# Slot outputs of a mixture of experts scattered into two rows per token and added at the end, instead of scattered with add into the output

### What does this kernel compute?

```python
router = xf @ Wg
top_logits, idx = jax.lax.top_k(router, K)          # K = 2 of E = 8 experts
probs = jax.nn.softmax(top_logits, axis=-1)
w = jnp.zeros((n, E)).at[jnp.arange(n)[:, None], idx].add(probs)
h = silu(einsum('tc,ech->eth', xf, W1)) * einsum('tc,ech->eth', xf, W2)
y = einsum('eth,ehc,te->tc', h, W3, w)
hs = silu(xf @ Ws1) * (xf @ Ws2)                    # shared expert, 704 hidden
y = y + hs @ Ws3
return h_in + y
```

### What was edited?

The slot outputs go to a new DRAM tensor `y_dram` with two rows per token. The row is 2 x token for the first choice and one more for the second, so no two slots write the same row. The scatter has no add, and no scatter waits for another one; the gating copy still waits for the scatter of slot s-2. When all have landed, both rows of each token are loaded on two queues, and VectorE adds them to `hb` in two steps per tile; `hb` is then stored to the output once. Seven of the nine shared down tiles stay in front of the slot loop; one is put around the last slot's down matmuls and one behind them. GpSimd computes three `w12l` and no `w3l` (before: four and four); VectorE computes the rest.

```diff
@@ sync
-            for i in range(TF):
-                sp_.wait_ge(s_o, i + 1)
-                sp_.dma_start(out2d[i * P:i * P + rows_of(i), :], hb[0:rows_of(i), i, :]).then_inc(out_init, 16)
-                if i == 4:
-
-                    sp_.wait_ge(slot_out, 2 * TF * 16)
-                    for s in range(2):
-                        sp_.dma_start(sl_x[:, s, :], slot_dram[s * P:(s + 1) * P, 0:C]).then_inc(sl_ld[s], 16)
-                    sp_.dma_start(tail[:, :, :], slot_dram[:, C:ROW].rearrange("(s p) c -> p s c", p=P)).then_inc(ld_tail, 16)
+            sp_.wait_ge(slot_out, 2 * TF * 16)
+            for s in range(2):
+                sp_.dma_start(sl_x[:, s, :], slot_dram[s * P:(s + 1) * P, 0:C]).then_inc(sl_ld[s], 16)
+            sp_.dma_start(tail[:, :, :], slot_dram[:, C:ROW].rearrange("(s p) c -> p s c", p=P)).then_inc(ld_tail, 16)
...
-            sp_.wait_ge(out_init, TF * 16)
-            sp_.wait_ge(sl_add, SLOTS * 16)
+            all_scattered(sp_)
+            for i in range(0, TF, 2):
+                load_y(sp_, i)
+            for i in range(TF):
+                sp_.wait_ge(o_r, i + 1)
+                sp_.dma_start(out2d[i * P:i * P + rows_of(i), :], hb[0:rows_of(i), i, :]).then_inc(o_out, 16)
+            sp_.wait_ge(o_out, TF * 16)
@@ helpers
-        POOL12, POOL3 = (0, 1, 2, 3), (4, 5, 6, 7)
+        POOL12 = (0, 1, 2)
+        BEFORE_SLOTS = 7
+        def load_y(q, i):
+            n = rows_of(i)
+            q.dma_start(yb[0:n, i, :], y_dram[2 * P * i:2 * (P * i + n), :].rearrange("(p k) c -> p (k c)", k=2)).then_inc(ld_y[i], 16)
+        def all_scattered(q):
+            for j in range(2):
+                q.wait_ge(y_out[j], 16 * ((SLOTS + 1 - j) // 2))
@@ gpsimd
-            for e in POOL3:
-                low(w3, w3l, w3h, e, E + e)
-            pool.wait_ge(out_init, TF * 16)
             pool.wait_ge(sl_g, 2)
             for s in range(SLOTS):
                 pool.wait_ge(sl_yr, s + 1)
-                if s:
-                    pool.wait_ge(sl_add, 16 * s)
                 pool.indirect_dma_start(
-                    out=out2d, out_offset=bass.IndirectOffsetOnAxis(ap=idx[:, s:s + 1], axis=0),
-                    in_=sl_y[:, s % 2, :], in_offset=None, bounds_check=T - 1, oob_is_err=False,
-                    compute_op=ALU.add).then_inc(sl_add, 16)
-            pool.wait_ge(sl_add, SLOTS * 16)
+                    out=y_dram, out_offset=bass.IndirectOffsetOnAxis(ap=idx[:, s:s + 1], axis=0),
+                    in_=sl_y[:, s % 2, :], in_offset=None, bounds_check=2 * T - 1, oob_is_err=False).then_inc(y_out[s % 2], 16)
@@ scalar
-                    act.wait_ge(sl_add, 16 * (s - 1))
+                    act.wait_ge(y_out[j], 16 * pair)
...
+            all_scattered(act)
+            for i in range(1, TF, 2):
+                load_y(act, i)
@@ vector
-                dve.tensor_copy(idx[:, :], tail[:, :, 0]).then_inc(sl_g, 1)
+                dve.tensor_scalar(twice[:, :], tail[:, :, 0], 2.0, 1.0, ALU.mult, ALU.add).then_inc(sl_d, 1)
+                dve.tensor_tensor(idx[:, :], twice[:, :], own[:, :], ALU.subtract).then_inc(sl_g, 1)
...
+            lows = [(low12, e) for e in range(E) if e not in POOL12] + [(low3, e) for e in range(E)]
+            for i in range(BEFORE_SLOTS):
+                shared_add(i)
+                for low, e in lows[i * len(lows) // (BEFORE_SLOTS - 1):(i + 1) * len(lows) // (BEFORE_SLOTS - 1)]:
                     low(e)
...
+            for i in range(BEFORE_SLOTS, TF):
+                shared_add(i)
+            def combine(i, k):
+                n = rows_of(i)
+                dve.tensor_tensor(hb[0:n, i, :], hb[0:n, i, :], yb[0:n, i, k * C:(k + 1) * C], ALU.add).then_inc((y_a, o_r)[k], 1)
+            for i in range(TF):
+                dve.wait_ge(s_o, i + 1)
+                dve.wait_ge(ld_y[i], 16)
+                combine(i, 0)
+                dve.wait_ge(y_a, i + 1)
+                combine(i, 1)
@@ tensor
+            for i in range(BEFORE_SLOTS):
+                shared_down(i)
+            x_turn(0, 0, 0)
...
-            pe.wait_ge(s_o, TF - 1)
+            pe.wait_ge(s_o, BEFORE_SLOTS)
             x_turn(1, 1, 0)
...
-            pe_body(2 * i + 2, 0, i + 1, turn=False, more=False)
+            h_turn(2 * i + 2, 0)
+            shared_down(BEFORE_SLOTS, 0, KS // 2)
+            down(2 * i + 2, 0, expert(2 * i + 2))
+            shared_down(BEFORE_SLOTS, KS // 2, KS)
+            for n in range(BEFORE_SLOTS + 1, TF):
+                shared_down(n)
```

More of the change, by code:

```diff
@@ L60, in fused_layer @@
     slot_dram = nc.dram_tensor("slot_dram", [SLOTS * P, ROW], F32, kind="Internal").ap()
+    y_dram = nc.dram_tensor("y_dram", [2 * T, C], F32, kind="Internal").ap()
     out2d = out.rearrange("b t c -> (b t) c")
@@ L99, in fused_layer @@
         w3l = nc.alloc_sbuf_tensor_at("w3l", [P, E, KH, C], F32R, offset=e0 + E * KC * 2 * H * 4)
+        yb = nc.alloc_sbuf_tensor_at("yb", [P, TF, 2 * C], F32, offset=e0)
         w30 = e0 + E * KC * 2 * H * 4
@@ L226, in fused_layer @@
         own = place("own", [P, SLOTS])
+        twice = place("twice", [P, SLOTS])
         gate = place("gate", [P, SLOTS])
@@ L249, in fused_layer @@
         mix_out = [sem(f"mix_out{b}") for b in range(B)]
-        slot_out, out_init = sem("slot_out"), sem("out_init")
+        slot_out, o_r, o_out = sem("slot_out"), sem("o_r"), sem("o_out")
         sl_ld = [sem(f"sl_ld{i}") for i in range(2)]
-        sl_add = sem("sl_add")
+        y_out = [sem(f"y_out{i}") for i in range(2)]
+        ld_y = [sem(f"ld_y{i}") for i in range(TF)]
         k_set, k_ready, k_empty, w3_z = sem("k_set"), sem("k_ready"), sem("k_empty"), sem("w3_z")
@@ L278, in fused_layer @@
         s_up, s_sil, s_h, s_dn, s_o = (sem(n) for n in ("s_up", "s_sil", "s_h", "s_dn", "s_o"))
-        sl_tx, sl_xh, sl_xl, sl_a, sl_b, sl_si, sl_hr, sl_th, sl_hh, sl_hl, sl_yp, sl_yr, sl_d, sl_g = (
+        sl_tx, sl_xh, sl_xl, sl_a, sl_b, sl_si, sl_hr, sl_th, sl_hh, sl_hl, sl_yp, sl_yr, sl_d, sl_g, y_a = (
             sem(n) for n in ("sl_tx", "sl_xh", "sl_xl", "sl_a", "sl_b", "sl_si", "sl_hr", "sl_th", "sl_hh", "sl_hl",
-                             "sl_yp", "sl_yr", "sl_d", "sl_g"))
+                             "sl_yp", "sl_yr", "sl_d", "sl_g", "y_a"))
         block = ctx.enter_context(nc.Block())
@@ L743, in h_high, with gated @@
                 act.activation(sl_hTh[:, j, :], ps[:, 4 * j + 2, 0:KH * P], ACT.Copy).then_inc(sl_hh, 1)
-            def gated(s, j, first=False):
+            def gated(s, j, pair, first=False):
                 act.wait_ge(sl_yp, s + 1)
                 if not first:
-                    act.wait_ge(sl_add, 16 * (s - 1))
+                    act.wait_ge(y_out[j], 16 * pair)
                 act.activation(sl_y[:, j, :], ps[:, 4 * j + 3, 0:C], ACT.Copy, scale=gate[:, bass.ds(s, 1)]).then_inc(sl_yr, 1)
@@ L753, in _, with act_body @@
             x_high(1, 1)
-            act.wait_ge(s_dn, TF)
+            act.wait_ge(s_dn, BEFORE_SLOTS)
             act.wait_ge(sl_g, 2)
-            def act_body(s, j, first=False):
+            def act_body(s, j, pair, first=False):
                 h_high(s, j)
@@ L760, in act_body @@
                 silu(s + 1, 1 - j)
-                gated(s, j, first)
+                gated(s, j, pair, first)
             silu(0, 0)
-            act_body(0, 0, True)
-            act_body(1, 1, True)
+            act_body(0, 0, 0, True)
+            act_body(1, 1, 0, True)
             with act.Fori(1, SLOTS // 2 - 1) as i:
-                act_body(2 * i, 0)
-                act_body(2 * i + 1, 1)
-            act_body(SLOTS - 3, 0)
+                act_body(2 * i, 0, i)
+                act_body(2 * i + 1, 1, i)
+            act_body(SLOTS - 3, 0, SLOTS // 2 - 1)
             h_high(SLOTS - 2, 1)
             silu(SLOTS - 1, 0)
-            gated(SLOTS - 2, 1)
+            gated(SLOTS - 2, 1, SLOTS // 2 - 1)
             h_high(SLOTS - 1, 0)
-            gated(SLOTS - 1, 0)
+            gated(SLOTS - 1, 0, SLOTS // 2)
+            all_scattered(act)
+            for i in range(1, TF, 2):
+                load_y(act, i)
         @block.vector
@@ L1107, in gates, with shared_add @@
                 dve.wait_ge(ld_tail, 16)
-                dve.tensor_copy(idx[:, :], tail[:, :, 0]).then_inc(sl_g, 1)
                 dve.tensor_tensor(dg[:, :], tail[:, :, 1], tail[:, :, 2], ALU.subtract).then_inc(sl_d, 1)
                 dve.tensor_tensor(own[:, :], tail[:, :, 3], esl[:, :], ALU.is_equal).then_inc(sl_d, 1)
-                dve.wait_ge(sl_d, 2)
+                dve.tensor_scalar(twice[:, :], tail[:, :, 0], 2.0, 1.0, ALU.mult, ALU.add).then_inc(sl_d, 1)
+                dve.wait_ge(sl_d, 3)
+                dve.tensor_tensor(idx[:, :], twice[:, :], own[:, :], ALU.subtract).then_inc(sl_g, 1)
                 dve.tensor_tensor(dg[:, :], dg[:, :], own[:, :], ALU.mult).then_inc(sl_d, 1)
-                dve.wait_ge(sl_d, 3)
+                dve.wait_ge(sl_d, 4)
```

(40 more changed lines are left out.)

### What did one profiled run look like?

The page is one execution under the profiler, slowest core; times in us unless marked ns, Lnnn a source line. Parts: engine busy times, 40 slices in busy tenths (PEclk is TensorE's granted clock), DMA queues, the critical chain, the costliest instruction groups (busy, mean ns, idle before and its releaser), DMA issues.

```text
span 344.3 us, 5444 instructions
## 1 busy us (share of the span) xinstructions
PE 289.6 (84%) x1731; PEld 256.3 (74%) x1732; DVE 166.4 (48%) x379; ACT 131.5 (38%) x250; POOL 103.9 (30%) x104
## 2 busy tenths in 40 slices
PE   3269899998999984899799999699897989889930
PEld 2258799998888672799699776499886878778820
DVE  0256766577565736753756568733233333322310
ACT  3023465696073305245442850035323333332310
POOL 9305000062000200005616779012233333323441
PEclk9999999999899968799999999879999999999985
DMA  6973139947404544920001335213333223342100
GB/s 181 198 242 129 39 105 365 394 160 257 46 20 63 177 59 70 272 72 0 2 1 46 126 127 104 70 36 63 61 60 58 50 47 56 56 61 39 12 0 0
DMA packets 47348, 33.78 MB, mean 98 GB/s; under 512 B 25230, under 2 KB 44606, under 8 KB 47314
## 3 DMA queue, kind: packets, MB, share of 16 engines
q1 hardware_dynamic: 41162, 23.18, 24.9%
q0 software_dynamic: 5680, 8.79, 12.2%
q10 hardware_dynamic: 488, 1.57, 1.7%
HBM read 22.71 MB, written 12.42 MB: 102 GB/s over the span
## 4 chain that ended last, share of the span: by engine, by line
PE 44%; DMA 34%; DVE 8%; ACT 6%; issue 5%; ACTq 1%; SPq 1%; POOL 0%; POOLq 0%; DVEq 0%
DMA out_dram<-sl_y,idx 25%; PE ps L1403 9%; PE ps L1258 6%; PE ps L1248 5%; PE ps L1471 5%; DMA xst<-in_x_dram 5%; PE ps L1214 4%; ACT sl_y L749 3%; DVE w3l L1016 3%; DMA mix_dram<-ogt 2%; PE ps L1485 2%; PE ps L1338 2%; DMA xs<-mix_dram 2%; PE ps L1279 1%; PE ps L1278 1%
## 5 line engine op out<-in xcount | busy, mean ns | idle before, releaser
L549 POOL DMA_INDIRECT out_dram<-sl_y,idx x25 | 39.0, 1559 | 83.3 <-ACT sl_y L749 74.8
L1132 DVE TENSOR_TENSOR sl_hTl<-ps,sl_hTh 128x384 fp32r<-128x384 f32 x25 | 13.9, 558 | 68.3 <-ACT sl_hTh L743 68.3
L749 ACT ACTIVATE sl_y<-ps,gate 128x256 f32<-128x256 f32 x25 | 11.9, 475 | 69.0 <-DMA out_dram<-sl_y,idx 61.8
L1485 PE MATMUL ps<-w12h,sl_xTh 128*128 x100 | 35.3, 353 | 0.0
L1485 PE MATMUL ps<-w12l,sl_xTh 128*128 x100 | 33.4, 334 | 0.0
L1485 PE MATMUL ps<-w12h,sl_xTl 128*128 x100 | 33.3, 333 | 0.0
L525 POOL TENSOR_TENSOR w12l<-w,w12h 128x1408 fp32r<-128x1408 f32 x4 | 12.8, 3230 | 55.8 <-ACT w12h L679 55.8
L1503 PE MATMUL ps<-w3h,sl_hTh 128*128 x75 | 22.9, 305 | 7.7 <-DVE sl_hTl L1132 7.5
L1403 PE MATMUL ps<-x2Th,ws12h 128*128 128x384 f32 (+1 forms) x72 | 24.8, 345 | 2.7 <-DVE hsT L1006 2.7
L1471 PE MATMUL ps<-ws,hsT 128*128 128x256 f32 (+3 forms) x108 | 26.7, 394 | 0.0
L1471 PEld LDWEIGHTS ps<-ws,hsT 128*128 128x128 f32 (+3 forms) x108 | 18.8, 186 | 7.3 <-issue 5.3
(11 more groups left out here) (231 smaller groups left out, 725.8 us busy)
## 6 DMA issues: line engine op xcount, KB each, us to landing
w<-in_L_ffn_W_dram SPq DMA_DIRECT2D x16, 352.0 KB, 8.4
slot_dram<-empty POOLq DMA_DIRECT2D x1, 3250.0 KB, 12.9
sl_x<-slot_dram SPq DMA_DIRECT2D x25, 128.0 KB, 2.0
w<-in_L_ffn_W_dram SPq DMA_DIRECT2D x8, 256.0 KB, 4.4
ws<-in_L_ffn_Ws_dram SPq DMA_DIRECT2D x2, 704.0 KB, 5.6
hb<-h_dram SPq DMA_DIRECT2D x1, 1024.0 KB
xs<-mix_dram SPq DMA_DIRECT2D x8, 128.0 KB, 2.1
out_dram<-hb SPq DMA_DIRECT2D x8, 128.0 KB
```

Source lines behind the costliest of these rows:

```text
L549: pool.indirect_dma_start(out=out2d, out_offset=bass.IndirectOffsetOnAxis(ap=idx[:, s:s + 1], axis=0), in_=sl_y[:, s % 2, :], in_offset=No ...
L749: act.activation(sl_y[:, j, :], ps[:, 4 * j + 3, 0:C], ACT.Copy, scale=gate[:, bass.ds(s, 1)]).then_inc(sl_yr, 1)
L1132: dve.tensor_tensor(sl_hTl[:, j, :], ps[:, 4 * j + 2, 0:KH * P], sl_hTh[:, j, :], ALU.subtract).then_inc(sl_hl, 1)
L1485: ins = pe.matmul(ps[:, 4 * j + n, 0:H], x[:, j, k * P:(k + 1) * P], w[:, at12], start=(k == 0 and w is w12hf and x is sl_xTh), stop=(k == ...
```

### What were the times without the change?

| what | value |
|---|---|
| time, median of 3 runs | 341.84 us (341.59 to 343.07) |
| span of the profiled execution | 344.3 us |
| busy share of TensorE, VectorE, ScalarE, GpSimd | 84%, 48%, 38%, 30% |
| share of the scatter-add DMA in the chain that ended last, whole span | 25% |
| share of it in that chain from 195 us on | 57.5% |
| scatter-add, issue to landing, median of 25 | 3.8 us |
| scatter without add to `slot_dram`, issue to landing, median of 18 | 2.7 us |
| load of 128 KB from `slot_dram`, issue to landing, median of 25 | 2.0 us |

### What did the forecast say?

The slot loop was taken as bound by scatter-adds, each waiting for the one before to land. Loop -23.5, front -5.5 and end +11.5 us sum to -17.5 us, so 324.5 us, range 317 to 331 us.

### Faster or slower?

The kernel now needs 4.3% less time.

| what | before | after |
|---|---|---|
| time, median | 342.45 us (341.59 to 344.47) | 328.47 us (326.42 to 329.87) |
| ratio, with its 95% interval | | 0.957 (0.952 to 0.963) |
| time and span of the profiled execution | span 344.3 us | 327.57 us, span 325.8 us |
| slot output scatter, GpSimd time of one | 1.55 us | 0.98 us |
| slot output scatter, issue to landing, median | 3.8 us | 2.4 us |

The kernel became 14.0 us faster, where 17.5 us were forecast; the time lies in the forecast range.

What follows compares the result with a forecast made beforehand.

Steps and rivals of the forecast that it cites:

- The main step: Slot loop: scatter-adds waiting for each other's landing, 4.59 us apart, bound it; without add TensorE sets the pace, 3.52 us.
- The loop term: First hidden transpose to last scatter: 113.5 us becomes 24 x 3.52 = 84.5, plus 4, plus 1: 90 us, gain 23.5 us.
- The term for the stage in front of the slot loop: Before the slot loop: first up matmul waits only for slot scatters and a 2.0 us load, gain 5.5 us.
- The step that failed: Before the slot loop: GpSimd's four subtractions go, and VectorE has room for five more between the shared tiles.
- Two shared tiles less in front of the loop: Before the slot loop: two tiles of 2.98 us leave, counted as part of the 5.5 us gain there.
- The end term: After the last landing: loads 6 us after 2 us latency, additions 0.8 us, store 2.1 us: about 11.5 us more.

### Why was the prediction right, and where its terms were off?

**The main step held.** The prediction said that the slot loop was held at 4.59 us per slot by scatters with add, each waiting for the landing of the one before it, while TensorE needs only 3.52 us, and that without them TensorE would set the pace. After the change the slots stand 3.53 us apart in the trace, and in the slot loop the chain that ends last runs through TensorE alone. From the first transpose of the hidden rows (TensorE's, between the up and the down matmuls) to the last scatter the time fell from 113.5 to 92.6 us. This is the main cause of the 14.0 us (342.45 to 328.47 us): the stage in front of it gained 2.7 us, and the end lost 7.6 us.

**But it was the wait and the add together, not the wait by itself.** The prediction put the gain down to scatters no longer waiting for each other. With that wait put back in the changed kernel, the time was 329.16 us, the same; a chained step without the add takes 3.2 to 3.3 us, less than TensorE's slot. With the add put back and the wait left out, 328.97 us, the same again; a scatter then lands in 3.8 us, but two buffers give it 7 us. Only the wait and the add together, 3.8 us of landing plus about 0.8 us to the start of the next, make 4.6 us and pass TensorE. So the second row per token, which makes the wait needless, and the plain write, which makes it short, would each have been enough for the loop. The kernel before shows what a short landing does even with wait and add: its last four scatter-adds each start 3.51 to 3.54 us after the one before, which landed in 2.7 us.

**The loop term was 2.7 us too large** (23.5 us forecast, 20.8 us measured). The sum had 90 us from the first hidden transpose to the last scatter (its terms, 84.5 + 4 + 1, make 89.5), and 92.6 us were measured. The first slot is one cause: from its hidden transpose to the next it took 223.38 - 217.96 = 5.4 us instead of 3.52 us, at a granted clock of 0.50, where 1 us had been allowed. The 23 slots behind it took 306.19 - 223.38 = 82.8 us, 3.60 us each instead of 3.52 us: every fourth has a gap of up to 0.27 us, where the program's loop over four slots branches, and a longer transpose behind it. From the last hidden transpose to the last scatter it took 4.4 us instead of 4 us.

**The term for the stage in front of the slot loop was wrong by half** (5.5 us forecast, though its own 219.7 to 214 us is 5.7 us; 2.7 us measured). Up to the first up matmul the gain was 3.7 us, and those matmuls then gave back 1.0 us. The step that failed is that VectorE had room for five more subtractions between the shared tiles at no cost. It had the time, but its subtractions, with both operands in SBUF, lengthened GpSimd's scatters to the slot table from 0.97 us to as much as 1.86 us; the 18 scatters took 26.0 us from first start to last instead of the 23.4 us before, and the first slot waits for the last of them. TensorE then stood idle for 3.8 us, and its clock fell to half for the first up matmuls, 3.90 us instead of the 2.86 us before the change. With the second operand of those subtractions read from PSUM (so that the low parts of the weights were not the real ones) the scatters went back to 0.97 us, the clock stayed up, and the kernel took 320.81 us, 7.7 us less. The Trainium skill states in "SBUF — State Buffer", section "Who interferes with whom", that a VectorE instruction with two SBUF inputs contends with a GpSimd instruction that reads SBUF, and that one with at most one SBUF input, outside the 2-port perf modes, does not contend. The trace agrees on both (1.86 us against 0.97 us), if the indirect scatter counts as such a read, which no run here shows by itself. The same section says that in a probe tensor_tensor did not stall DMA, and gives a reason that it calls inferred: writing descriptors needs the write interface, and tensor_tensor shares only the read interface. Here tensor_tensor lengthened the indirect scatters, and the measurement decides.

**Two shared tiles less in front of the loop were worth nothing.** The prediction counted them to the gain in front. With all nine in front the kernel took 328.30 us, the same as with seven: there they fill a pause in which TensorE waits anyway, and the first slot then took 3.58 us instead of 5.4 us, at the full clock.

**The end term was 3.9 us too large** (11.5 us more forecast, though its terms make 10.9 us; 7.6 us measured), by misses that partly cancel. The loads of the two rows per token were sized by bandwidth, 6 us and 2 us of latency, with 0.8 us of additions behind them, 8.8 us in all. In fact the first load took 3.4 us and eighteen additions then took 7.5 us, 10.9 us in all: VectorE paced that part. Against it, the last scatter landed in 2.1 us instead of 2.7 us, and the prediction left standing in the new end the 4.9 us that had followed the landing of the last scatter-add before the change (336.73 + 2.7 us to the end at 344.3 us), and added a store of 2.1 us. After the change the span ends 325.8 - 323.64 = 2.2 us behind the last addition, store included. What filled those 4.9 us before is not shown by either trace, and was not tried.

### What carries over to other kernels?

When a change removes a wait and shortens the transfer that is waited for, size each alone against the next limit: here a chained scatter cost nothing once landing plus issue (3.2 us) was shorter than TensorE's work of one slot (3.5 us). Before moving elementwise work from one engine to another, look at what runs beside it: here VectorE's subtractions with two operands in SBUF lengthened GpSimd's scatters from 0.97 us to as much as 1.86 us, and it mattered because the next stage waited for the last of them. TensorE's pause in front of the slot loop cost twice, 3.8 us idle and about 3.5 us at half the clock behind it; two tiles of work that was due anyway filled it and left the time the same (328.30 us).

### What did the runs show of the hardware that was not expected?

- An indirect scatter of 128 rows of 1 KB took GpSimd 1.55 us with add and 0.98 us without, and 3.8 us and 2.4 us to land.
- A trace's releaser can mislead: in the chain before the change ScalarE's gated copy stands ahead of most scatter-adds, but the last of those copies ended at 332.93 us and the last scatter-add, which belongs to it, started at 336.73 us. What released it was the landing of the scatter before; the copy that the chain puts ahead of a scatter-add is the next slot's.
- Setting 2.3 MB to zero by one DMA from 48 partitions took 28.8 us to land from GpSimd's queue while weights were being loaded, and a line of SyncE's queue took 9.86 us instead of 1.01 us; sent from SyncE's queue with little other traffic it took 17.3 us and cost nothing that the time shows (328.97 us).
